# Second halves of some maximum-score units are written to the result bank that stands empty

### Which function is being tuned?

```python
x = x + _L0_xattn_ref(_layernorm(x), ctx_1024, ...)   # cross, 16 heads of 32, 1024 queries, 2048 keys
x = x + _L0_ffn_ref(_layernorm(x), ...)               # self attention, 16 heads, plus a mixture of experts
...
scores  = jnp.einsum('bhqd,bhkd->bhqk', Q, K) / scale
weights = jax.nn.softmax(scores, axis=-1)             # needs the row's maximum
attn    = jnp.einsum('bhqk,bhkd->bhqd', weights, V)
```

### Which lines change?

The second halves of units 1, 3, 9, 11, 13 and 15 (in self of units 1 and 3) go to the bank of `ps_o` that holds nothing at that moment. They signal `third_full` and `third_free` in place of `a_full[1]` and `a_free[1]`, and the counts of the latter pair are worked out anew. Units of the opening (head 0, and the first three of head 1) stay as they were. The first matmul with the values of a head waits for the reduction of unit 3's half, which shares its bank. The order of instructions on the engines stays.

```diff
+    THIRD = [1, 3] + [a for a in range(9, NA, 2) if a <= NK - 1] if PAIRS else []
+    FIRST_THIRD = len(THIRD) + 1
+    def third_uses(n, a):
+        return n * len(THIRD) + THIRD.index(a)
+    def bank_uses(i, n, a, early):
+        if i == 0 or not THIRD:
+            return n * NU + a
+        if early:
+            return n * NA + a
+        return n * (NA - len(THIRD)) + a - sum(x < a for x in THIRD) + FIRST_THIRD
...
                     for i in range(2):
+                        k = kc * WA + i * (WA // 2)
+                        if i == 1 and a in THIRD and not early:
+                            pe.wait_ge(third_free, third_uses(n, a))
+                            if a == 1:
+                                pe.wait_ge(row_out, n * 2)
+                            elif a > 3:
+                                pe.wait_ge(o_free[u % 2], j * 2 + (u // 2 + 1))
+                            bank = ps_o[u % 2 if a > 3 else 1 - u % 2]
+                            pe.matmul(bank[:, :], qst[u][0:96, qt * P:(qt + 1) * P], kst[u][0:96, k:k + WA // 2],
+                                      start=True, stop=True, skip_group_check=True).then_inc(third_full, 1)
+                            continue
+                        at = bank_uses(i, n, a, early)
                         if not isinstance(at, int) or at > 0:
                             pe.wait_ge(a_free[i], at)
...
-            def with_v(j, u, s):
+            def with_v(j, u, s, emptied=False):
...
+                    if emptied:
+                        pe.wait_ge(third_free, third_uses(j * HU + u + 1, 3) + 1)
...
                     for i in range(2):
-                        dve.wait_ge(a_full[i], n * NU + (a + 1))
+                        if i == 1 and a in THIRD and not early:
+                            dve.wait_ge(third_full, third_uses(n, a) + 1)
+                            dve.tensor_reduce(mx[:, a, i:i + 1], ps_o[u % 2 if a > 3 else 1 - u % 2][:, :], X,
+                                              ALU.max).then_inc(third_free, 1)
+                            continue
+                        dve.wait_ge(a_full[i], bank_uses(i, n, a, early) + 1)
                         dve.tensor_reduce(mx[:, a, i:i + 1], ps_a[i][:, :], X, ALU.max).then_inc(a_free[i], 1)
```

More of the change, by code:

```diff
@@ L974, in attention @@
         row_full, row_out = t.sem("row_full"), t.sem("row_out")
+        third_full, third_free = t.sem("third_full"), t.sem("third_free")
         LOADS = 6
@@ L1067, in _, with unit @@
         def _(pe):
-            def unit(j, u, a):
+            def unit(j, u, a, early=False):
                 if u >= HU:
                     j, u = j + 1, u - HU
-                at = (j * HU + u) * NU + a
+                n = j * HU + u
                 if a == NA and PAIRS:
@@ L1095, in unit @@
                     for i in range(2):
+                        k = kc * WA + i * (WA // 2)
[10 more added lines that the diff above has]
+                        at = bank_uses(i, n, a, early)
                         if not isinstance(at, int) or at > 0:
                             pe.wait_ge(a_free[i], at)
-                        k = kc * WA + i * (WA // 2)
                         pe.matmul(ps_a[i][:, :], qst[u][0:96, qt * P:(qt + 1) * P], kst[u][0:96, k:k + WA // 2],
                                   start=True, stop=True).then_inc(a_full[i], 1)
-            def with_v(j, u, s):
+            def with_v(j, u, s, emptied=False):
                 pe.wait_ge(exp_done[s % 2], (j * HU + u) * (NK // 2) + (s // 2 + 1))
@@ L1171, in pair @@
                     for k in (s - 2, s - 1):
-                        with_v(j, u, k)
+                        with_v(j, u, k, left is None or left >= 1)
                 elif not isinstance(n, int) or n > 0:
@@ L1187, in _ @@
             pe.wait_ge(preset, HU + 2)
+            if THIRD:
+                pe.sem_inc(third_full, FIRST_THIRD)
             for a in range(NA + 1):
-                unit(0, 0, a)
+                unit(0, 0, a, True)
             for a in range(EARLY):
-                unit(0, 1, a)
+                unit(0, 1, a, True)
             all_turns(pe, step, end)
@@ L1252, in unit @@
                     for i in range(2):
-                        dve.wait_ge(a_free[i], n * NU + NA)
+                        dve.wait_ge(a_free[i], bank_uses(i, n, NA, early))
+                    if THIRD and not early:
+                        dve.wait_ge(third_free, n * len(THIRD) + len(THIRD))
                     dve.tensor_reduce(negm[:, :], mx[:, :, :].rearrange("p (q c) i -> p q (c i)", c=NKC), X, ALU.max,
@@ L1305, in _ @@
                 dve.memset(oT[i][:, :], 0.0).then_inc(preset, 1)
+            if THIRD:
+                dve.sem_inc(third_free, FIRST_THIRD)
             for a in range(NA + 1):
-                unit(0, 0, a)
+                unit(0, 0, a, True)
             for a in range(EARLY):
-                unit(0, 1, a)
+                unit(0, 1, a, True)
             all_turns(dve, step, end)
```

### What does the profiler show before the change?

How to read it: one execution, slowest core, us unless ns; L and a number is a source line. 1 busy time by engine, 2 the same in 40 slices (tenths; PEclk the granted TensorE clock), 3 DMA queues, 4 the chain that set the end, 5 groups by cost and what they waited for, 6 DMA issues and landing times. The chain is left out here.

```text
span 3912.4 us, 39434 instructions
## 1 busy us (share of the span) xinstructions
PE 3406.9 (87%) x13568; PEld 1900.9 (49%) x13568; DVE 2295.7 (59%) x3962; ACT 1315.1 (34%) x1694; POOL 1376.1 (35%) x1381
## 2 busy tenths in 40 slices
PE   8999699999799899869999979998949647796976
PEld 6787444444478644334444447773323223333444
DVE  4442466666443466557888846657857744654552
ACT  2111055555420055504555532004505313141332
POOL 1111000000000000025777733774444777777740
PEclk9999799999899899979999989998969868898987
DMA  6454512221241322153444334325243354222110
GB/s 202 145 158 133 132 33 49 49 48 20 84 151 43 86 71 57 30 118 75 103 93 94 87 116 152 106 90 142 75 126 92 95 141 106 74 55 81 54 49 14
DMA packets 337823, 355.08 MB, mean 91 GB/s; under 512 B 207904, under 2 KB 215008, under 8 KB 337264
## 3 DMA queue, kind: packets, MB, share of 16 engines
q1 hardware_dynamic: 269232, 210.17, 20.3%
q0 software_dynamic: 55168, 136.70, 12.6%
q10 hardware_dynamic: 13248, 5.95, 0.6%
HBM read 255.91 MB, written 96.76 MB: 90 GB/s over the span
## 5 line engine op out<-in xcount | busy, mean ns | idle before, releaser
L518 POOL DMA_INDIRECT smp_rows<-table,smp_idx x1280 | 1295.2, 1012 | 1091.5 <-issue 452.7
L1250 DVE TENSOR_REDUCE cross_mx<-cross_ps_a 128x1 f32<-128x512 f32 x1024 | 658.4, 685 | 268.0 <-PE cross_ps_a L1099 247.0
L1220 ACT ACTIVATE cross_p<-cross_ps_b 128x1024 f32<-128x1024 f32 x512 | 496.6, 1021 | 416.4 <-PE cross_ps_b L1120 411.4
L1109 PE MATMUL cross_ps_o<-cross_p,cross_v 128*33 128x512 f32 x2048 | 490.3, 600 | 0.0
L1099 PE MATMUL cross_ps_a<-cross_kst,cross_qst 96*128 96x512 f32 x1024 | 431.4, 474 | 60.4 <-DVE cross_oT L1305 51.5
L1099 PEld LDWEIGHTS cross_ps_a<-cross_kst,cross_qst 96*128 96x128 f32 x1024 | 183.1, 196 | 370.6 <-issue 156.4
L743 POOL IOTA self_pos_i<- 128x640 int32 x1 | 1.6, 1620 | 909.6 <-POOLq L86 909.6
L1120 PE MATMUL cross_ps_b<-cross_qst,cross_kst 97*128 97x512 f32 x1024 | 286.9, 402 | 0.3 <-PE cross_ps_o L1109 0.3
L1120 PEld LDWEIGHTS cross_ps_b<-cross_qst,cross_kst 97*128 97x128 f32 x1024 | 191.6, 191 | 53.7 <-issue 12.1
L1250 DVE TENSOR_REDUCE self_mx<-self_ps_a 128x1 f32<-128x512 f32 x256 | 164.8, 686 | 88.6 <-PE self_ps_a L1099 82.1
L1109 PEld LDWEIGHTS cross_ps_o<-cross_p,cross_v 128*33 128x33 f32 x2048 | 98.0, 110 | 229.5 <-issue 202.1
(11 more groups left out here) (465 smaller groups left out, 5664.7 us busy)
## 6 DMA issues: line engine op xcount, KB each, us to landing
smp_rows<-table,smp_idx POOLq DMA_INDIRECT x1280
table<-proj_kv POOLq DMA_DIRECT2D x32, 512.0 KB, 8.8
cross_kst<-k_hi SPq DMA_DIRECT2D x64, 256.0 KB, 5.6
moe_raw<-in_L_ffn_W_experts SPq DMA_DIRECT2D x16, 1024.0 KB
v<-proj_vo POOLq DMA_DIRECT2D x8, 1056.0 KB, 5.9
cross_v<-v SPq DMA_DIRECT2D x32, 264.0 KB, 6.3
proj_x<-in_ctxT SPq DMA_DIRECT2D x8, 1024.0 KB
k_hi<-proj_kh POOLq DMA_DIRECT2D x8, 1024.0 KB, 4.8
```

Source lines behind the costliest of these rows:

```text
L518: pool.indirect_dma_start(self.rows[u][:, s, :], None, table, bass.IndirectOffsetOnAxis(self.idx[u][:, s:s + 1], 0)).then_inc(self.gathere ...
L1109: mm = pe.matmul(ps_o[u % 2][64 * i:64 * i + V1, :], v[u][:, s if KT == 1 else 2 * s + i, :], p[s % PR][:, i * HALF:(i + 1) * HALF], start ...
L1220: act.activation(p[s % PR][:, :], ps_b[s % 2][:, :], ACT.Exp, scale=SCALE).then_inc(exp_done[s % 2], 1)
L1250: dve.tensor_reduce(mx[:, a, i:i + 1], ps_a[i][:, :], X, ALU.max).then_inc(a_free[i], 1)
```

### How fast was the old version?

| | us |
|---|---|
| median of 3 runs (lowest, highest) | 3911.27 (3906.56, 3913.64) |
| profiled execution, its span | 3914.26, 3912.4 |
| PE busy / DVE busy / ACT busy / POOL busy | 3406.9 / 2295.7 / 1315.1 / 1376.1 |
| cross units: 1024 PE halves (`cross_ps_a`, L1099) | 431.4 |
| cross reductions: 1024 DVE (`cross_mx`, L1250) | 658.4 |
| self units: 256 DVE reductions (`self_mx`, L1250) | 164.8 |
| values in cross: 2048 PE (`cross_ps_o`, L1109) | 490.3 |

### What did the forecast say?

The prediction took TensorE's order to set the pace in the whole attentions. Gains of 22 us (first cross), 17 (second) and 7 (self), about 46 together, from 3911.3 us gave 3865 us, range 3845 to 3890.

### Did it help?

The kernel now needs 1.2% less time.

The changed kernel takes 3863.22 us (median; 3859.76 to 3865.02), before 3911.3 us: a ratio of 0.9878, with a 95% interval of 0.986 to 0.9895. That is 48 us less; 46 us were forecast.

A forecast was written before the change was run, and what follows sets the result against it.

The forecast's parts named there:

- The step that carried it: Attentions' odd units: the second half's wait for a bank costs TensorE's path about 0.25 us each, which the change removes.
- Counting uses: Uses of the empty bank at 0.25 us: 89 in each cross, 22 us each; 29 in self, 7 us.
- The discount for the second cross: Second cross: some three quarters of the 22 us counted, 17 us, because VectorE also sums samples there.
- a general fullness: Second cross: VectorE, busy 87.81 of 100 us, comes near to being full with a pair some 6% shorter.
- little room to move forward: Second cross: GpSimd's gathers, paced by VectorE, idle only 5.84 us before one of the last groups, can hardly start earlier.
- The rival: New waits with register arithmetic delay matmuls 0.3 us on 207 uses, ending at 3922 us; slower by over 0.2%: chance 0.03.

### Why was the prediction right?

**The step that carried it held: one wait of 0.25 us per odd unit.** In the steady state before, the second half of each odd unit waited for VectorE to reduce the second half of the even unit ahead of it, in the same bank. Its weight load started 0.41 us late, and the matmuls with the values followed 0.82 us after the unit's first matmul; in a pair where the bank had been free early it was 0.56 us. The forecast took the difference, 0.25 us, as the price of one wait, and not the 0.41 us of idle weight load. That was the right size: a pair of steps of the first cross went from 4.15 to 3.90 us, and a head of eight pairs, six of them with such a unit, from 33.6 to 32.1 us. The 0.41 us is not lost in full. With the wait put back the second weight load starts 0.59 us after the first one (888.71 and 889.30 us), and without it 0.21 us (893.12 and 893.33), which is 0.38 us sooner; but the values' first load then comes 0.56 us behind the second load in place of 0.43. What is left is 0.25 us. Why that second distance grows was not tested; the two halves' matmuls, which now follow each other closely, stand ahead of it.

**The wait is the cause, and nothing else in the change is.** With the one wait put back, and the empty bank, the new semaphore pair and the new counts kept, the kernel took 3915.75 us, 1.0008 of the time before (0.9998 to 1.0018), and the weight load was 0.41 us late again. The granted clock was 1.00 in the steady part of the first cross in both kernels (700 to 800 us), so the clock has no part in it. With three of the six units only, the first cross gained 11.6 in place of 22.4 us. One late bank holds up TensorE because its matmuls run in their order: the values' matmuls stood behind the late half, though their own inputs had long been ready (in the steady pair before, ScalarE had ended those exponentials at 918.58 us, and the values' matmuls began at 921.87). The Trainium skill says the same on its page "TensorE: Matmul & The Clock Gate", section "Step-by-step: what each phase is for" ("The MATMULs themselves stay in program order"): only weight loads are pulled ahead. The trace agrees: without the wait the second half's weight load starts at 893.33 us, beside the first half's matmul of 893.32, and the matmuls start in the order of the program (893.32, 893.56 and 893.89 us).

**Counting uses gave the stages.** The count of uses, of second halves that go to the empty bank, was 89 in each cross and 29 in self. At 0.25 us these are 22 us for the first cross (measured 22.4) and 7 us for self (6.1). In self the steady heads gave the full 0.5 us for two uses, from 17.04 to 16.53 us; the rest was lost in its first head, where one pair took 6.66 us in place of 5.47. That pair is one that the change leaves alone, and TensorE's clock differed there: the stage began with a granted clock of 0.50, the lower of its two levels (1.2 GHz), in both kernels; TensorE was busy throughout this pair, and the clock rose to 1.00 late in it, so that its mean over the pair was 0.69 before and 0.56 after the change. With three uses per head in the crosses and self left as in the kernel before, the pair took 6.92 us at 0.53. Length times clock is 3.7 to 3.8 us in all three, so this loss does not come from the handover.

**The discount for the second cross came out in size, which was luck, and was right only in part in its cause.** The forecast counted 17 of 22 us there, three quarters, a share that it did not work out from any row, because VectorE, which also sums samples there, was busy 87.81 of 100 us. Measured were 16.7 us. With the sums cut to some 0.2 us each the stage took 504.16 us in place of 513.07, as long as the first cross, with all its gathers going on: VectorE's sums held back the missing part. But it was not a general fullness, as the forecast had it (VectorE was busy 90.73 of 100 us after the change, not full). Of a head's eight pairs of steps, named by their first step, 6, 8, 10 and 14 had their 0.25 us whole, while in most heads 0 and 12 had little or none of it. Around them, where the row of maxima is made, sums bunch ahead of the reductions. In pair 12 the turn of that row then waits for VectorE, with up to 1.15 us idle ahead of it in place of 0.84. In pair 0 VectorE reaches the even unit late, and the first half of the next odd unit, which has no other bank to go to, waits up to 0.85 us. The kernel before showed a sign of it: from the third head of the second cross on its pair 0 already took 4.20 to 4.58 us, in place of some 4.15 in the first.

The forecast also held that GpSimd's gathers, paced by VectorE, had little room to move forward. That step did not hold: a tile's first gather does wait for VectorE's sums (one started 0.83 us after the last of them ended), but the gathers moved forward with the stage. Their last one starts some 3 us behind the stage's last result both before (2303.62 and 2301.02 us) and after (2255.28 and 2251.80 us), and the next stage begins 10.3 us after that last gather in both, 48.3 us earlier (2313.91 to 2265.59 us).

**The rest is not explained and is small.** The three stages gained 45 us, the profiled spans differ by 52.4 us (3912.4 and 3860.0) and the medians by 48. The surplus lies in pieces of one to three us between the stages, in code that is the same in both; single runs of the kernel before differ by as much (3906.56 to 3913.64 us).

**The rival did not occur.** The fear was that the new waits with register arithmetic delay each matmul by some 0.3 us. After the change the distance from the unit's first matmul to the values is 0.57 us, against 0.56 us in the unhindered pair before, so they cost nothing that shows in the first cross's loop.

### What carries over to other kernels?

A wait of the bottleneck engine is worth what the work behind it moves forward. Read that as the distance between the firm starts around the wait, and compare it with the same place in a pair where the wait happened to be absent; the idle time shown beside the late instruction can be well above it (0.41 against 0.25 us here). Multiply by a count of uses taken from the code, stage by stage, and look in each stage for the engine that serves the other end of the handover: where it has other work in bunches, the wait comes back at another place, here as a first half that waits up to 0.85 us. A bank that stands empty for most of a head took over part of a two-bank handover here at no cost in instructions' time (a reduction takes 686 ns after and 685 before), as long as what it is filled with next waits for its reader.

### What was not expected of the hardware?

With the wait put back beside the new ones, pair 14 of the first cross took some 4.22 us in most heads, in place of 4.15. Its second half's weight load came 1.41 us after VectorE began the even unit's two reductions (892.44 and 893.85 us), against 1.34 us in a pair of 4.15 us (887.96 and 889.30 us). So some 0.07 us more went by after the reduction's end. Whether that is the price of several waits in a row, and which of them bears it, was not separated.
